# A selective scan stage: convolution and skip term moved to the matmul engine, one-instruction softplus, one multiply moved to GpSimd

**Profiler page.** The page is one execution under the profiler, slowest core; times in us unless marked ns, Lnnn a source line. Parts: engine busy times, 40 slices in busy tenths (PEclk is TensorE's granted clock), DMA queues, the critical chain, the costliest instruction groups (busy, mean ns, idle before and its releaser), DMA issues.

```text
span 3157.9 us, 42161 instructions; the slowest of 8 cores (3148.8 to 3157.9 us)
## 1 busy us (share of the span) xinstructions
PE 2223.2 (70%) x12340; PEld 1122.5 (36%) x12562; DVE 2345.2 (74%) x2123; ACT 1648.6 (52%) x2254; POOL 1513.8 (48%) x740
## 2 busy tenths in 40 slices
PE   4777677798999999753666666666666666566656
PEld 2333333433444444332333333333333333333322
DVE  4566656574433443578999999999999999999855
ACT  3465655552122112134666676666766667665555
POOL 2001000000121222006887878888788787888823
PEclk8888888799999999976888777877788877777788
DMA  9235431232575566222443545435454354534532
GB/s 170 22 27 56 36 34 11 42 87 42 93 101 84 94 97 105 84 71 59 102 101 88 127 107 124 103 86 131 107 123 97 91 128 107 120 108 110 168 133 80
DMA packets 208708, 288.47 MB, mean 91 GB/s; under 512 B 73172, under 2 KB 94074, under 8 KB 208422
## 3 DMA queue, kind: packets, MB, share of 16 engines
q1 hardware_dynamic: 106322, 211.55, 26.2%
q0 software_dynamic: 101760, 74.00, 18.0%
q10 hardware_dynamic: 404, 0.21, 0.0%
HBM read 326.95 MB, written 36.70 MB: 115 GB/s over the span
## 4 chain that ended last, share of the span: by engine, by line
PE 39%; DVE 26%; issue 21%; ACT 11%; POOL 1%; DMA 1%; DVEq 1%; ACTq 0%; SPq 0%; POOLq 0%; another core or an unknown queue 0%
DVE H L1867 11%; PE PS L1462 5%; PE PS L597 4%; PE PS L1071 4%; PE PS L1117 3%; PE PS L1074 3%; PE PS L1129 3%; PE PS L1513 3%; PE PS L1089 3%; DVE XC L1831 2%; ACT DA L1721 2%; PE PS L866 2%; PE PS L1523 2%; POOL PR L1363 1%; DVE DT L1840 1%
## 5 line engine op out<-in xcount | busy, mean ns | idle before, releaser
L1363 POOL TENSOR_TENSOR PR<-H,CRS 128x1024 bf16<-128x1024 bf16 x512 | 1194.1, 2365 | 262.1 <-DVE H L1867 235.5
L1513 PE MATMUL PS<-DG,UT 128*128 128x128 bf16 x4096 | 396.9, 255 | 485.7 <-DVE H L1867 483.8
L1721 ACT ACTIVATE DA<-DT,ACOL 128x1024 bf16<-128x1024 bf16 x512 | 574.3, 1144 | 84.3 <-DVE H L1867 76.5
L1867 DVE TENSOR_TENSOR_SCAN H<-DA,ZEROB,PS 128x1024 bf16<-128x1024 bf16 x256 | 587.7, 2329 | 25.0 <-ACT CARRY L1725 16.1
L1867 DVE TENSOR_TENSOR_SCAN H<-DA,CARRY,PS 128x1024 bf16<-128x1024 bf16 x256 | 584.9, 2327 | 27.8 <-ACT DA L1721 17.9
L1513 PEld LDWEIGHTS PS<-DG,UT 128*128 128x128 bf16 x4096 | 311.0, 114 | 741.4 <-issue 724.7
L1523 PE MATMUL PS<-PR,EYEB 128*128 128x512 bf16 x922 | 357.7, 467 | 24.9 <-issue 11.4
L1164 DVE SCALAR_TENSOR_TENSOR X<-PS,X 128x1024 f32<-128x1024 f32 x160 | 195.6, 1222 | 194.5 <-PE PS L1129 180.9
L1462 PE MATMUL PS<-HLN,WIN 128*128 128x512 bf16 x1003 | 282.7, 424 | 20.7 <-ACT SPR L1699 17.0
L577 POOL DMA_DIRECT2D WHD<-L_attn_Wq x8 | 7.9, 988 | 430.2 <-PE PS L597 382.4
L597 PE MATMUL PS<-ZLN,WHD 128*128 128x512 bf16 x751 | 191.8, 411 | 4.0 <-DVE ZLN L417 1.8
(11 more groups left out here) (251 smaller groups left out, 3623.0 us busy)
## 6 DMA issues: line engine op xcount, KB each, us to landing
CRS<-bc_rows SPq DMA_DIRECT2D x512, 256.0 KB, 3.8
WEA<-L_ffn_w POOLq DMA_DIRECT2D x8, 2048.0 KB, 18.8
WEB<-L_ffn_w POOLq DMA_DIRECT2D x8, 2048.0 KB, 18.2
WIN<-wmsc SPq DMA_DIRECT2D x64, 256.0 KB, 4.6
WS<-L_ffn_sw POOLq DMA_DIRECT2D x24, 512.0 KB, 8.8
X<-x_in SPq DMA_DIRECT2D x8, 1024.0 KB, 15.8
wmsc<-L_attn_m_Win POOLq DMA_DIRECT2D x32, 256.0 KB, 15.8
RKD<-L_ffn_rhs SPq DMA_DIRECT2D x16, 512.0 KB, 7.0
```

The costliest lines, as they stand in the source:

```text
L1363: g.tensor_mul(PR[m % 4][:], H[m % 4][:], CRS[m % NCR][:]).then_inc(pr_g, 1)
L1513: mm = t.matmul(P2[m % 2][:, tt * 128:(tt + 1) * 128], UT[u % 2][:, tt * 128:(tt + 1) * 128], DG[:, sl * L + tt * 128:sl * L + (tt + 1) * ...
L1721: s.activation(DA[m % 4][:], DT[u % 2][:], AF.Exp, scale=ACOL[c // 2][:, dt * N + n:dt * N + n + 1]).then_inc(da_ok, 1)
L1867: v.tensor_tensor_scan(H[m % 4][:], DA[m % 4][:], P2[m % 2][:, :], ZEROB[:, 0:1] if c % 2 == 0 else CARRY[:, k:k + 1], ALU.mult, ALU.add). ...
```

**Old kernel.**

| what | before |
|---|---|
| measured time, median of 3 runs | 3163.72 us (3162.46 to 3215.07) |
| span of the profiled execution, slowest core | 3157.9 us |
| last feed-forward matmuls, before the scan stage's layer norm | end near 1327 us |
| first convolution tap on VectorE | 1394.51 us |
| last tap of the first chunk's eight tiles | ends at 1433.6 us |
| first scan starts | 1460.91 us |
| last gate (`y + Dp*x`) starts | 2996.67 us |
| VectorE / GpSimd / ScalarE / TensorE busy, 1600 to 2000 us | 386.0 / 325.2 / 274.5 / 261.1 of 400 us |
| granted TensorE clock, same stretch | 0.79 |
| TensorE busy, 1503 to 1702 us, the projecting units of chunk 0 | 33.5 + 31.8 + 32.6 + 31.8 = 129.6 of 199 us, clock 0.81 to 0.87 |
| first tap (TENSOR_SCALAR) and U on VectorE, means | 1077 ns x28, 707 ns x32 |
| scans in a row, 2964.18 us on | 13 in 29.20 us |

**Task.**

```python
xz = h @ Win
x, z = jnp.split(xz, 2, axis=-1)
xp = jnp.pad(x, ((0, 0), (D_CONV - 1, 0), (0, 0)))
x = sum((xp[:, k:k + h.shape[1], :] * Wconv[None, None, :, k] for k in range(D_CONV))) + bconv   # D_CONV = 4
x = silu(x)
dbc = x @ Wx
dt = softplus(dbc[..., :DT_RANK] @ Wdt + bdt)
dA = exp(dt[..., None] * A);  dBx = dt[..., None] * Bm[:, :, None, :] * x[..., None]
# 16 states per channel: hc = dA_t * hc + dBx_t;  y = sum over the states of hc * C_t
y = (y + Dp * x) * silu(z)
return y @ Wout
```

**Modification.** The taps of the convolution become diagonal bf16 matrices, built by GpSimd during the feed-forward stage (`images`), kept in DRAM and loaded into `TAPS`; the convolution is 8 matmuls of 512 columns per tile on TensorE, from a bf16 copy of the projection. `Dp*x` becomes four matmuls with diagonal matrices (high and low bf16 part of Dp), which open the accumulation of `y_sum`. Softplus is one ScalarE activation that writes the step size. `U` is made by GpSimd after step 7 of the unit before. `y * silu(z)` is one VectorE product from PSUM. `H` has 6 buffers in place of 4, `DA` 8 in place of 4, `DG` 16 slots in place of 18, and `y_sum` follows three steps behind in place of two. The z projection moves to steps 1 and 2, the convolutions to steps 4 and 5, and the x projections to steps 11 to 14 of the unit before, in whole halves of 8 matmuls.

```diff
-        NDG = 18
+        NDG = 16
         NCR = 4
+        NH = 6
+        NA = 8
...
+            def images():
+                g.wait_ge(par_in, 16 * 8)
+                eye = bass.AP(EYEB, 0, [[128, 128], [0, 32], [1, 128]])
+                for dr, img in ((0, TAPS), (1, TPI)):
+                    g.tensor_mul(img[:].rearrange("p (a b) -> p a b", b=128), eye,
+                                 bass.AP(WCV[dr], 0, [[32, 128], [1, 32], [0, 128]])).then_inc(im_g, 1)
+                eye = bass.AP(EYEB, 0, [[128, 128], [0, 8], [1, 128]])
+                for dr in range(2):
+                    dp = MBC[dr][:, 2 * KT:3 * KT]
+                    g.tensor_copy(DPH[dr][:], dp).then_inc(im_g, 1)
+                    g.wait_ge(im_g, 4 * dr + 3)
+                    g.tensor_sub(DPL[dr][:], dp, DPH[dr][:]).then_inc(im_g, 1)
+                    g.wait_ge(im_g, 4 * dr + 4)
+                    for k, t in enumerate((DPH[dr], DPL[dr])):
+                        g.tensor_mul(bass.AP(DPI[dr], k * 128, [[2048, 128], [256, 8], [1, 128]]), eye,
+                                     bass.AP(t, 0, [[8, 128], [1, 8], [0, 128]])).then_inc(im_g, 1)
+
...
-                g.tensor_mul(PR[m % 4][:], H[m % 4][:], CRS[m % NCR][:]).then_inc(pr_g, 1)
+                g.tensor_mul(PR[m % 4][:], H[m % NH][:], CRS[m % NCR][:]).then_inc(pr_g, 1)
+
+            def step_input(u):
+                c, dt = divmod(u, KT)
+                g.wait_ge(sp_s, u + 1)
+                g.wait_ge(xs_ok, u + 1)
+                g.wait_ge(ut_mm, u)
+                g.tensor_mul(U[:], DT[u % 2][:], XS[c % 2][:, dt * L:(dt + 1) * L]).then_inc(u_g, 1)
 
...
-            def gate_z(u):
-                c, dt = divmod(u, KT)
-                xs = XS[c % 2][:, dt * L:(dt + 1) * L]
-                g.wait_ge(g_v, u + 1)
-                g.wait_ge(z_ok, u + 1)
-                g.tensor_mul(xs if c < 2 else xs[:, ::-1], YS[:], ZT[:]).then_inc(g_g, 1)
-
...
-                if n == 2 and u >= 1:
-                    gate_z(u - 1)
-                if c >= 1 and dt == 0 and n == 13:
+                if n == 7 and u + 1 < NU:
+                    step_input(u + 1)
...
+            def conv(i, dst):
+                dt = i % KT
+                t.wait_ge(xz_s, 3 * (i + 1))
+                for half in range(2):
+                    for k in range(4):
+                        mm = t.matmul(dst[:, half * QC:(half + 1) * QC], TAPS[:, (dt * 4 + k) * 128:(dt * 4 + k + 1) * 128],
+                                      XZ[i % 2][:, half * QC + k:(half + 1) * QC + k], start=(k == 0), stop=(k == 3))
+                mm.then_inc(cv_mm, 1)
 
...
+            def skip_term(u):
+                c, dt = divmod(u, KT)
+                t.wait_ge(dpd_in, 16 * (u // 16 + 1))
+                t.wait_ge(xs_ok, u + 1)
+                if u >= 1:
+                    t.wait_ge(g_v, u)
+                for half in range(2):
+                    for k in range(2):
+                        t.matmul(YP[:, half * QC:(half + 1) * QC], DPD[:, (dt * 2 + k) * 128:(dt * 2 + k + 1) * 128],
+                                 XS[c % 2][:, dt * L + half * QC:dt * L + (half + 1) * QC], start=(k == 0), stop=False)
 
...
             def y_sum(m):
                 u, n = divmod(m, N)
+                if n == 0:
+                    skip_term(u)
                 t.wait_ge(pr_g, m + 1)
-                if n == 0 and u >= 1:
-                    t.wait_ge(g_v, u)
                 for half in range(2):
                     mm = t.matmul(YP[:, half * QC:(half + 1) * QC], EYEB[:], PR[m % 4][:, half * QC:(half + 1) * QC],
-                                  start=(n == 0), stop=(n == N - 1))
+                                  start=False, stop=(n == N - 1))
                 mm.then_inc(y_mm, 1)
...
+                pre, pro = projects(u - 1), projects(u)
...
+                if m >= 3:
+                    y_sum(m - 3)
+                if n in (1, 2):
+                    if n == 1:
+                        if pre:
+                            t.wait_ge(xz_s, 3 * (first_tile(u - 1) + 1) + 2)
+                        elif c >= 1 and dt == 1:
+                            t.wait_ge(o_ev, 8 * c)
+                        elif c < 3 and dt == 7:
+                            t.wait_ge(bt_ok, c + 2)
+                        else:
+                            t.wait_ge(ut_ok, u + 1)
+                    elif pre:
+                        t.wait_ge(xz_s, 3 * (first_tile(u - 1) + 2))
+                        if (first_tile(u - 1) // KT) % 2 == 0:
+                            t.wait_ge(tl_s, (8 if c >= 1 else 0) + first_tile(u - 1) % KT + 2)
+                    else:
+                        t.wait_ge(ut_ok, u + 1)
+                    in_half(win_index(u, 0), c, n - 1)
+                if pre and n == 4:
+                    i = first_tile(u - 1)
+                    t.wait_ge(z_ok, u + 1)
+                    if c in (1, 2):
+                        t.wait_ge(tap_in, 16 * c)
+                    conv(i, PB2)
+                if pre and n == 5:
+                    t.wait_ge(xs_ok, first_tile(u - 1) + 1)
+                    conv(first_tile(u - 1) + 1, PB2)
+                if n == (6 if pre else 4) and not last:
+                    if pre:
+                        t.wait_ge(xs_ok, first_tile(u - 1) + 2)
+                    else:
+                        t.wait_ge(z_ok, u + 1)
                     rates(u + 1)
...
+                if n == 10 and not last:
+                    turn_u(u + 1)
+                if pro and n in (11, 12):
+                    i = first_tile(u)
+                    if n == 12:
+                        t.wait_ge(ut_ok, u + 2)
+                    in_half(win_index(u, 1), c + 1, n - 11)
+                if pro and n in (13, 14):
+                    i = first_tile(u)
+                    t.wait_ge(xz_s, 3 * i + n - 11)
+                    if n == 14 and (c + 1) % 2 == 0:
+                        t.wait_ge(tl_s, 8 + i % KT + 1)
+                    in_half(win_index(u, 2), c + 1, n - 13)
...
-            def rates_in(u):
+            def softplus(u):
                 c, dt = divmod(u, KT)
-                bias = MBC[c // 2][:, KT + dt:KT + dt + 1]
                 s.wait_ge(dp_mm, u + 1)
-                if u >= 1:
-                    s.wait_ge(dt_v, 2 * u - 1)
-                else:
-                    s.wait_ge(cv_op, 32)
-                    s.wait_ge(xs_ok, 8)
-                s.activation(SPL[:, 0:L], PB2[:, :], AF.Abs, bias=bias).then_inc(sp_s, 1)
-                s.activation(SPR[:], PB2[:, :], AF.Relu, bias=bias).then_inc(sp_s, 1)
-
-            def softplus(u):
-                s.wait_ge(sp_s, 4 * u + 1)
-                s.activation(SPL[:, 0:L], SPL[:, 0:L], AF.Exp, scale=-1.0).then_inc(sp_s, 1)
-                s.wait_ge(sp_s, 4 * u + 3)
-                s.activation(SPL[:, 0:L], SPL[:, 0:L], AF.Ln, bias=C_ONE).then_inc(sp_s, 1)
+                if u >= 2:
+                    s.wait_ge(da_ok, N * (u - 1))
+                    s.wait_ge(u_g, u - 1)
+                s.activation(DT[u % 2][:], PB2[:, :], AF.Softplus,
+                             bias=MBC[c // 2][:, KT + dt:KT + dt + 1]).then_inc(sp_s, 1)
 
...
-                if m >= 4:
-                    s.wait_ge(sc_v, m - 3)
-                    carry(m - 4)
+                if m >= NA:
+                    s.wait_ge(sc_v, m - NA + 1)
                 if n == 0:
-                    s.wait_ge(dt_v, 2 * u + 1)
-                s.activation(DA[m % 4][:], DT[u % 2][:], AF.Exp, scale=ACOL[c // 2][:, dt * N + n:dt * N + n + 1]).then_inc(da_ok, 1)
+                    s.wait_ge(sp_s, u + 1)
+                s.activation(DA[m % NA][:], DT[u % 2][:], AF.Exp, scale=ACOL[c // 2][:, dt * N + n:dt * N + n + 1]).then_inc(da_ok, 1)
 
             def carry(m):
                 if (m // 128) % 2 == 0:
-                    s.copy(CARRY[:, m % 128:m % 128 + 1], H[m % 4][:, L - 1:L]).then_inc(cy_ok, 1)
+                    s.wait_ge(sc_v, m + 1)
+                    s.copy(CARRY[:, m % 128:m % 128 + 1], H[m % NH][:, L - 1:L]).then_inc(cy_ok, 1)
 
...
+                if n == 9:
+                    z_silu(u)
+                    if pre:
+                        x_silu(first_tile(u - 1))
+                        x_silu(first_tile(u - 1) + 1)
+                    if not last:
+                        softplus(u + 1)
+                if n == 14 and not last:
                     ut_evict(u + 1)
-                if c < 3 and dt == 5 and n == 12:
...
-            def conv(i, k):
-                c, dt = divmod(i, KT)
-                w = WCV[c // 2]
-                xz, xc = (XZs[i % 2], XCs[i % 2]) if i < 8 else (XZB, XC)
-                if k == 0:
-                    v.wait_ge(xz_s, 3 * (i + 1))
-                    if i >= 8:
-                        v.wait_ge(xs_ok, i)
-                    elif i >= 2:
-                        v.wait_ge(xs_ok, i - 1)
-                    if c >= 2 and dt == 0:
-                        for j in (2, 3):
```

(134 more changed lines are left out.)

231 lines of the change are left out of this document (86 added, 145 removed).

**Outcome.** New time over old: 0.9322, so faster.

The kernel after takes 2948.42 us (median of 2945.08, 2946.64, 2950.20 and 3169.46 us), the kernel before 3163.66 us: ratio 0.9322, 95% interval 0.931 to 0.9335, 215 us less.

What follows compares the result with a forecast made beforehand. GpSimd was to bound plain units, VectorE those with diagonals or residuals, TensorE coming close in projecting ones. The units summed to 1393 us, 143 less than 1536; 3164 - 143 + 11 gave 3032 us, range 2990 to 3100.

Steps and rivals of the forecast that it cites:

- VectorE sets the pace at 48 us a unit, and 250 us of its 1536 leave it: First scan to last gate: VectorE sets the pace for 1536 us, 48 a unit; losing 250 us leaves it 1290.
- The taps were counted at 156 us: VectorE's work: most of 96 later convolution taps leave it, about 156 us with the first taps of the table.
- GpSimd is next, at 39.6 us a unit, so a plain unit takes 40.5 us: Plain units: GpSimd, with products of 1194 us in all, needs 39.6 us a unit; 40.5 us expected for each of 13.
- A projecting unit takes 45 us, because TensorE comes close and whole halves stall scans: 12 projecting units: TensorE matmul work reaches 38.7 us; whole halves between injections stall some scans, so 45 us each.
- About 44 us for a unit with diagonals, 50 us for one with diagonals and residuals: Units with diagonals or residuals: VectorE still leads, at about 44 us for each of 4 and 50 for each of 3.
- 8 us are lost ahead of the first scan: Before the first scan: 64 more TensorE matmuls of 0.3 us replace 40 us of VectorE taps; about 8 us lost.
- 3 us for building the images on GpSimd: Building the images costs GpSimd some 30 us where it mostly waits; counted as 3 us lost.
- a round trip through PB2: Rival, projecting units: added matmuls and PB2 round trips keep TensorE's clock low, 64 us each, kernel near 3290; over 2% slower 0.03.

**Why the prediction was wrong.**

The direction and the pace setter were right; the size was not: 3032 us were predicted, with a range from 2990 to 3100 us, and 2948.4 us came. Three steps failed. GpSimd was taken to bound the plain units, from a mean that held contention which the change removes, and the projecting units (the 12 of 32 units in which the next chunk is projected as well) were priced at 45 us and took 41.1. The stretch ahead of the first scan was to get 8 us longer and got 8 us shorter.

The main cause of the 215 us: 220 us of work left VectorE in the scan stage (busy 1473 us before, 1253 us after, idle 64 and 81 us), and VectorE set the pace before and after. Two runs on the old kernel show that this work is worth time without any new order or buffer: without three of the four convolution taps it took 3067 us in place of 3162, and with the one-activation softplus alone 3130 us (ratio 0.9897). The deeper buffers are the condition in the new order: with 4 buffers of H and of DA in use the new kernel took 3098.6 us, with nearly the same VectorE work (1259 us) and 231 us of idle time. In the old order they were not tried alone; VectorE idled only 64 us there, and more than that deeper buffers could not have taken out of this stretch. What each part of the new order is worth by itself isn't shown either.

Point by point:

- *VectorE sets the pace at 48 us a unit, and 250 us of its 1536 leave it.* Right in kind. The work fell by 220 us, to 1253 us. The taps were counted at 156 us, which holds the 16 that ran before the first scan; between the first scan and the last gate they took 110.3 + 27.2 = 137.5 us.
- *GpSimd is next, at 39.6 us a unit, so a plain unit takes 40.5 us.* This step failed. The 39.6 us came from the busy time of the products in the kernel before, 1194 us for 512 of them. The median product took 2.12 us there; the sum was raised by products that ran beside VectorE's taps and its step-size instruction. A product beside a tap with two float32 tiles as inputs took 2.89 us, and beside scans alone 2.12. The change took these instructions away, so the products fell to 1122 us. By the median GpSimd needs 17 x 2.12 = 36.0 us a unit, less than VectorE: 16 scans, one each 2.25 us, and the gate at 1.2 are 37.2. Plain units took 38.0 and 38.5 us in the mean. With U moved back from GpSimd to VectorE the kernel got 17 us slower, not faster. Twelve such units at 2 to 2.5 us too much are 27 us of the error. The Trainium skill, page "SBUF — State Buffer", section "Who interferes with whom", says that a VectorE instruction with two SBUF inputs contends with a GpSimd instruction that reads SBUF, and one with at most one SBUF input outside the two-port modes doesn't. The traces agree: the scan, which reads one full tile from SBUF and the other from PSUM, left the product at 2.12 us, and the two-input tap made it 2.89 us.
- *A projecting unit takes 45 us, because TensorE comes close and whole halves stall scans.* Mis-sized: 41.1 us, 12 x 3.9 = 47 us of the error, the largest term. The added matmuls were priced at the old clock (0.30 us each; 20 of them are 6.0 us, not the 6.3 of the forecast) on top of 32.4 us a unit. In fact four such units hold 131.0 us of matmul time in 162 us after, against 129.6 in 199 before, with 20 more matmuls in three of them: the granted clock was 0.89 to 0.96 in place of 0.81 to 0.87, that is, more of the time at 2.4 GHz and less at 1.2 GHz. The stalls are real but small: with three of four taps left out of the matmuls the projecting units took 39.2 us, and the kernel 2910.3 us, 38 us less.
- *About 44 us for a unit with diagonals, 50 us for one with diagonals and residuals.* Too low: measured from gate to gate (gate: the product with silu(z) that ends a unit) they took 49.5 and 48.4 us. The first stretch holds 7 of the 8 diagonals of VectorE, so the two are taken together: 97.9 in place of 94 us, 12 us more than forecast in three chunks. The first and the last unit took 87.2 us together, 3 us more than forecast.
- *8 us are lost ahead of the first scan.* This step failed too: the first scan was 8 us earlier (1452.9 in place of 1460.9 us), 16 us of the error. TensorE did become the bound there (busy 45.1 of the 50 us from 1391 to 1441 us), but it ran at the full granted clock (1.00, before 0.86), 64 convolution matmuls took 15.0 us and not 19, and the chain behind them got shorter: one activation makes the step size, and U no longer stands behind four diagonals on VectorE.
- *3 us for building the images on GpSimd.* Nothing was lost: the last operand of the scan stage's layer norm was started at 1390.35 us before and 1390.36 us after.
- *Not foreseen: the depth of the buffers.* The forecast held a round trip through PB2, the one PSUM buffer that projections and convolutions share, to be a risk for TensorE alone and gave the deeper buffers no term. The runs show 151 us that hang on them: with H at 4 buffers alone the kernel took 3021 us, 74 us more than with 6, nearly all in the two chunks where ScalarE copies carries, and with DA at 4 as well 3098.6 us. ScalarE's silu(z) then comes late, and with 4 and 4 TensorE waits 163 us in all for it, ahead of injections. Page "Perfetto Trace Analysis" of the Trainium skill, section "Optimization Strategy", says that the same gap coming back on the engine that should be saturated can mean too few buffers for the next tile. The traces agree: with 4 and 4 buffers VectorE waited 56 times for an injection, 165.3 us in all, and with 6 and 8 those waits came to 18.0 us.

The misses add up to 81 of the 84 us: 47 + 27 - 12 - 3 in the stage, 16 ahead of it, 3 for the images, and 3 behind the last gate.

**What to carry to other kernels.**

Take an engine's price for the new kernel from the median of the instruction, or from a stretch that has only the neighbours which stay: a mean may hold the cost of the very instructions that the change removes. When one engine sets the pace, work taken from it can come back almost one for one (here 203 us of 220), but it needn't: in the old order, without three taps VectorE had 115 us less work and the stage got 79 us shorter. Part of what decides is how far every engine that serves it may run ahead: with less lead in the new order 151 us of the gain were gone. Count that lead in steps through all in-order queues, small copies too. Work added to a TensorE that often waits may cost little busy time, as here, where its granted clock rose from 0.78 to 0.88, and still cost latency where other engines wait for each result.

**What the runs showed that was not expected.**

- 320 more matmuls of 512 columns, and TensorE was busy 974 us in place of 996, at a granted clock of 0.88 in place of 0.78.
- GpSimd's product of 128x1024 bf16 took 2.12 us beside a scan and 2.89 us beside a tap that reads two float32 tiles. The other way round, VectorE's U took a median of 0.66 us in the old kernel, and 1.15 us where it began 0.6 us before the end of a product, in the run with U moved back to VectorE.
- Four buffers of H cost 74 us, nearly all of it in the two chunks in which ScalarE makes 0.18 us carry copies. VectorE's waits for the copies themselves stayed at 16 us, so it seems to be their place in ScalarE's queue that cost the time; no run moved them.
- The Softplus activation over 128x1024 took 1.11 us, and its table load 1.28 us.
